# Layer norms of an audio tower: half of the tiles scaled by ScalarE, gamma and beta in the eviction, weights turned beside the double norm

**Profiler page.** How to read it: one execution, slowest core, us unless ns; L and a number is a source line. 1 busy time by engine, 2 the same in 40 slices (tenths; PEclk the granted TensorE clock), 3 DMA queues, 4 the chain that set the end, 5 groups by cost and what they waited for, 6 DMA issues and landing times. The chain is left out here.

```text
span 15873.5 us, 534711 instructions
## 1 busy us (share of the span) xinstructions
PE 11876.9 (75%) x229387; PEld 9185.6 (58%) x229387; DVE 9920.1 (62%) x25205; ACT 6812.4 (43%) x17929; POOL 2710.7 (17%) x2025
## 2 busy tenths in 40 slices
PE   5614786887477388888888878888898876858887
PEld 4512475666355266666666656666676665735554
DVE  6561156777610677777777767777777744438875
ACT  3100124665121277777777733333333331336652
POOL 0008700000178022222222211111111100000001
PEclk9555557888587599999999978888998887969986
DMA  0312331001443311111111122222222272168863
GB/s 23 108 32 44 47 72 49 22 22 32 103 85 43 97 32 30 30 32 30 30 31 30 30 57 54 51 53 51 53 49 57 52 193 64 39 209 250 252 179 74
DMA packets 1828998, 1107.69 MB, mean 70 GB/s; under 512 B 1097198, under 2 KB 1751441, under 8 KB 1808657
## 3 DMA queue, kind: packets, MB, share of 16 engines
q1 hardware_dynamic: 1599239, 1015.52, 25.7%
q0 software_dynamic: 227328, 57.19, 2.6%
HBM read 585.55 MB, written 484.53 MB: 67 GB/s over the span
## 5 line engine op out<-in xcount | busy, mean ns | idle before, releaser
L3021 PE MATMUL recur_acc<-recur_R,recur_E 128*32 128x128 f32 x49152 | 1540.8, 278 | 48.3 <-issue 39.6
L3021 PEld LDWEIGHTS recur_acc<-recur_R,recur_E 128*32 128x32 f32 x49152 | 1346.1, 112 | 131.1 <-issue 109.0
L2543 ACT ACTIVATE delta_B0l<-delta_pS 64x256 f32<-64x256 f32 x1968 | 744.0, 378 | 543.4 <-PE delta_pS L2403 502.2
L3089 DVE TENSOR_TENSOR recur_pr<-recur_K,recur_e 124x64 f32<-124x64 f32 (+31 forms) x1024 | 751.8, 734 | 217.0 <-ACT recur_e L2963 171.1
L2543 ACT ACTIVATE delta_B1l<-delta_pS 64x256 f32<-64x256 f32 x1968 | 743.8, 378 | 272.6 <-PE delta_pS L2403 245.0
L2963 ACT ACTIVATE recur_e<-recur_H,recur_mx 124x64 f32<-124x64 f32 x1008 | 350.8, 348 | 1128.8 <-DVE recur_mx L3116 1128.5
L2566 POOL TENSOR_TENSOR delta_QK<-delta_QK,delta_mx 128x512 f32<-128x512 f32 x369 | 384.6, 1042 | 2572.7 <-DVE delta_mx L2644 2572.7
L2403 PE MATMUL delta_pM<-delta_B 64*64 64x128 f32 x7872 | 557.0, 279 | 277.1 <-DVE delta_Z L2604 177.2
L3094 DVE TENSOR_REDUCE recur_dot<-recur_pr 124x1 f32<-124x64 f32 (+31 forms) x1024 | 737.0, 720 | 34.1
L3115 DVE SCALAR_TENSOR_TENSOR recur_H<-recur_acc,recur_rm,recur_H 124x64 f32<-124x64 f32 (+1 forms) x1536 | 436.3, 284 | 503.3 <-PE recur_acc L3030 461.3
L2403 PE MATMUL delta_pM<-delta_B1l 64*64 64x128 f32 (+1 forms) x11808 | 707.3, 258 | 40.7 <-ACT delta_B1l L2546 36.8
(11 more groups left out here) (638 smaller groups left out, 34870.4 us busy)
## 6 DMA issues: line engine op xcount, KB each, us to landing
scr<-rel_BD SPq DMA_DIRECT2D x128, 1288.0 KB
rel_sc<-scr SPq DMA_DIRECT2D x128, 861.0 KB
xnT<-ln_xT SPq DMA_DIRECT2D x64, 492.0 KB, 3.0
kr<-delta_QK SPq DMA_DIRECT2D x492, 64.0 KB
ur<-delta_Uf SPq DMA_DIRECT2D x492, 64.0 KB, 2.5
zz<-delta_Z SPq DMA_DIRECT2D x492, 64.0 KB, 2.4
recur_K<-kr SPq DMA_DIRECT2D x64, 448.0 KB
recur_H<-zz SPq DMA_DIRECT2D x64, 448.0 KB
```

The lines of the kernel that those rows point to most:

```text
L2543: ins = nc.scalar.activation(new[h, :, 0, :], pS[k][HALF[1 - x], 0:4, :], ACT.Copy)
L3021: nc.tensor.matmul(acc[a][32 * q:32 * q + 32, 0:2 * FD].rearrange("p (w d) -> p w d", w=2), E[a][:, EQ * q + 32 * j:EQ * q + 32 * j + 32], ...
L3089: V.tensor_tensor(pr[0:cp, 0:n, :], K[a][0:cp, r0:r0 + n, :], e[a][0:cp, None, :].to_broadcast([cp, n, FD]), ALU.mult).then_inc(s_own[a], 1)
```

**Starting point.**

| what | us |
|---|---|
| median of three executions | 15862.0 |
| the profiled execution's own time | 15874.96 |
| its span in the profile | 15873.5 |
| VectorE busy, 1964 to 2047 (ln2), of 83 | 71.34 |
| VectorE busy, 3949 to 4040 (ln3), of 91 | 71.81 |
| VectorE busy, 5163 to 5353 (ln4), of 190 | 178.95 |
| VectorE busy, 5355 to 5403 (weights turned), of 48 | 6.39 |
| VectorE busy, 13030 to 13119 (ln6), of 89 | 71.64 |
| VectorE busy, 13943 to 14029 (ln7), of 86 | 71.31 |
| ScalarE: one root of 123x8 / one eviction of 128x492 in ln4 | 0.301 / 0.580 |

**Computes.**

```
def _layernorm(x, axis=-1, eps=1e-05):
    m = jnp.mean(x, axis=axis, keepdims=True)
    v = jnp.var(x, axis=axis, keepdims=True)
    return (x - m) / jnp.sqrt(v + eps)

def _L2_attn_ref(x, W_slow, W_out, ln_gamma, ln_beta):
    mu = x.mean(-1, keepdims=True)
    var = x.var(-1, keepdims=True)
    normed = (x - mu) / jnp.sqrt(var + 1e-05) * ln_gamma + ln_beta
    qkvb = (normed @ W_slow.T).reshape(slen, bsz, H, 5 * D + 2)
    ...
    out = hs.reshape(slen, bsz, H * D) @ W_out.T
    return x + out
```

**Modification.** VectorE scales four tiles of a group and ScalarE the other four, with the reciprocal root as scale and minus the mean times it as bias; for that VectorE computes the shift. In the double norm the split is two and six, for both norms; gamma and beta become scale and bias of the eviction of the turned tile, where they stand one per partition; buffers go from five to eight, and the second norm runs one to three groups behind. The setup step with its barrier goes from all norms. The weight stage becomes a class that the double norm calls: GpSimd issues its 49 loads and 3 stores, TensorE transposes four tiles at a time between the norm's groups, VectorE copies them.

```diff
...
+class SlowBeside:
+    GROUPS = 7
+    FIRST = 8
+    def __init__(self, nc, c, W, dst, Wout, dst_out):
+        self.nc, self.c, self.W, self.dst, self.Wout, self.dst_out = nc, c, W, dst, Wout, dst_out
+        self.NR = 5 * KW // 128
...
+    def allocate(self, st):
+        self.w = st.sb("sw_w", [128, self.NR + 1, D])
+        self.wt = st.sb("sw_wt", [D, self.NR + 1, 128])
+        self.wo = st.sb("sw_wo", [D, 4, 128])
+        self.wot = st.sb("sw_wot", [128, 4, D])
+        self.tp = [st.ps(f"sw_tp{i}", [D, 4, 128]) for i in range(2)]
...
+    def gpsimd(self, pool):
+        nc, NR, W = self.nc, self.NR, self.W
+        HR = 5 * FD + 2
+        src_kind = [0, 1, 3, 2, 4]
+        for n in range(NR):
+            kind, hp = divmod(n, 4)
+            for a in range(2):
+                r = (2 * hp + a) * HR + src_kind[kind] * FD
+                nc.gpsimd.dma_start(self.w[a * FD:(a + 1) * FD, n, :], W[r:r + FD, :]).then_inc(self.s_in, 16)
+        for hd in range(FH):
+            r = hd * HR + 5 * FD
+            nc.gpsimd.dma_start(self.w[2 * hd:2 * hd + 2, NR, :], W[r:r + 2, :]).then_inc(self.s_in, 16)
+        nc.gpsimd.dma_start(self.wo[:], self.Wout.rearrange("o (c k) -> o c k", c=4)).then_inc(self.s_in, 16)
+        pool.wait_ge(self.s_cp, self.GROUPS)
+        nc.gpsimd.dma_start(self.dst[:, 0:5 * KW], self.wt[:, 0:NR, :].rearrange("p n k -> p (n k)")).then_inc(self.s_out, 16)
+        nc.gpsimd.dma_start(self.dst[:, 5 * KW:PROJ], self.wt[:, NR, 0:2 * FH]).then_inc(self.s_out, 16)
+        nc.gpsimd.dma_start(self.dst_out[:, :, :], self.wot[:]).then_inc(self.s_out, 16)
+        pool.wait_ge(self.s_out, 48)
+    def tensor(self, pe, q):
+        i = q - self.FIRST
+        if not 0 <= i < self.GROUPS:
+            return
+        nc, NR, ident = self.nc, self.NR, self.c.ident
+        if i == 0:
+            pe.wait_ge(self.s_in, 16 * (2 * NR + FH + 1))
+        if i >= 2:
+            pe.wait_ge(self.s_cp, i - 1)
+        tp = self.tp[i % 2]
+        if i < 5:
+            for k in range(4):
+                ins = nc.tensor.transpose(tp[:, k, :], self.w[:, 4 * i + k, :], ident[:])
+        elif i == 5:
+            ins = nc.tensor.transpose(tp[:, 0, 0:2 * FH], self.w[0:2 * FH, NR, :], ident[0:2 * FH, 0:2 * FH])
+        else:
+            for k in range(4):
+                ins = nc.tensor.transpose(tp[:, k, :], self.wo[:, k, :], ident[:])
+        ins.then_inc(self.s_tp, 1)
+    def vector(self, dve, q):
+        i = q - self.FIRST
+        if not 0 <= i < self.GROUPS:
+            return
+        V, NR = self.nc.vector, self.NR
+        dve.wait_ge(self.s_tp, i + 1)
+        tp = self.tp[i % 2]
+        if i < 5:
+            ins = V.tensor_copy(self.wt[:, 4 * i:4 * i + 4, :], tp[:])
+        elif i == 5:
+            ins = V.tensor_copy(self.wt[:, NR, 0:2 * FH], tp[:, 0, 0:2 * FH])
+        else:
+            ins = V.tensor_copy(self.wot[:], tp[:])
+        ins.then_inc(self.s_cp, 1)
+def ln_stage(nc, c, name, src, dst, dstT, second=None, beside=None):
+    twice = second is not None
+    NG, NB = NT // CT, 8 if twice else 5
+    XA = 6 if twice else 4
+    XD = CT - XA
     with Stage(nc, name) as st:
         h = [st.sb(f"h{q}", [HT, CT, D]) for q in range(NB)]
         xT = [st.sb(f"xT{q}", [D, CT, HT]) for q in range(NB)]
         stats = [st.sb(f"stats{q}", [HT, CT, 6]) for q in range(NB)]
         mv = [st.sb(f"mv{q}", [HT, CT, 2]) for q in range(NB)]
         rstd = [st.sb(f"rstd{q}", [HT, CT]) for q in range(NB)]
+        shift = [st.sb(f"shift{q}", [HT, CT]) for q in range(NB)]
...
-            gb = st.sb("gb", [HT, 2, D])
-            z = [st.sb(f"z{q}", [HT, CT, D]) for q in range(2)]
-            s_z = st.sem("z_ready")
+        if twice:
+            gb = st.sb("gb", [D, 2])
+            z = [st.sb(f"z{q}", [HT, CT, D]) for q in range(3)]
+            zstats = [st.sb(f"zstats{q}", [HT, CT, 6]) for q in range(2)]
...
-        with st.step() as block:
-            @block.sync
-            def _(sp):
-                if second is not None:
-                    for k in range(2):
-                        sp.dma_start(gb[:, k, :], wide(second[k], HT)).then_inc(s_w, 16)
-                    sp.wait_ge(s_w, 32)
-            @block.vector
-            def _(dve):
-                V.memset(epsc[:], EPS).then_inc(s_own, 1)
-                dve.wait_ge(s_own, 1)
...
                 for q in range(NB):
                     load(q)
+                if twice:
+                    for k in range(2):
+                        sp.dma_start(gb[:, k:k + 1], second[k].rearrange("(p a) -> p a", a=1)).then_inc(s_w, 16)
                 for q in range(NG):
                     if dst is not None:
                         sp.wait_ge(s_x, q + 1)
+                        sp.wait_ge(s_xa, q + 1)
                         for p in SPLIT:
                             sp.dma_start(tiles(dst, q)[p], h[q % NB][p]).then_inc(s_st[q % NB], 16)
-                    if dstT is not None:
-                        sp.wait_ge(s_cp, 2 * (q + 1))
-                        sp.dma_start(dstT[:, q * (CT * HT):(q + 1) * (CT * HT)], xT[q % NB][:].rearrange("p a d -> p (a d)")).then_inc(s_st[q % NB], 16)
+                    sp.wait_ge(s_cp, 2 * (q + 1))
+                    sp.dma_start(dstT[:, q * (CT * HT):(q + 1) * (CT * HT)], xT[q % NB][:].rearrange("p a d -> p (a d)")).then_inc(s_st[q % NB], 16)
                     if q >= 1 and q - 1 + NB < NG:
                         sp.wait_ge(s_st[(q - 1) % NB], PER * ((q - 1) // NB + 1))
                         load(q - 1 + NB)
...
+            if beside:
+                @block.gpsimd
+                def _(pool):
+                    beside.gpsimd(pool)
             @block.vector
             def _(dve):
                 own = Chain(dve, s_own)
-                def statistics(q):
-                    n, k = q // NB, q % NB
-                    dve.wait_ge(s_in[k], 32 * (n + 1))
+                own(V.memset(epsc[:], EPS))
+                def measure(x, stat, m, done):
                     for t in range(CT):
-                        V.bn_stats(stats[k][:, t, :], h[k][:, t, :]).then_inc(s_own, 1)
+                        V.bn_stats(stat[:, t, :], x[:, t, :]).then_inc(s_own, 1)
                     own.n += CT
                     dve.wait_ge(s_own, own.n)
                     for t in range(CT):
-                        ins = V.bn_aggr(mv[k][:, t, :], stats[k][:, t, :])
-                    ins.then_inc(s_mv[k], 1)
+                        ins = V.bn_aggr(m[:, t, :], stat[:, t, :])
+                    ins.then_inc(done, 1)
+                def statistics(q):
+                    k = q % NB
+                    dve.wait_ge(s_in[k], 32 * (q // NB + 1))
+                    if q >= NB:
+                        dve.wait_ge(s_xa, q - NB + 1)
+                    measure(h[k], stats[k], mv[k], s_mv[k])
                 def scale(q):
                     k = q % NB
                     dve.wait_ge(s_sq, q + 1)
                     own(V.reciprocal(rstd[k][:], rstd[k][:]))
-                    for t in range(CT):
+                    V.scalar_tensor_tensor(shift[k][:].unsqueeze(2), mv[k][:, :, 0:1], -1.0, rstd[k][:].unsqueeze(2), ALU.mult, ALU.mult).then_inc(s_sh, 1)
+                    for t in range(XD):
                         ins = V.tensor_scalar(h[k][:, t, :], h[k][:, t, :], mv[k][:, t, 0:1], rstd[k][:, t:t + 1], ALU.subtract, ALU.mult)
                     ins.then_inc(s_x, 1)
                 def statistics_z(q):
-                    k = q % NB
                     dve.wait_ge(s_x, q + 1)
-                    for t in range(CT):
-                        V.bn_stats(stats[k][:, t, :], h[k][:, t, :]).then_inc(s_own, 1)
-                    own.n += CT
-                    dve.wait_ge(s_own, own.n)
-                    for t in range(CT):
-                        ins = V.bn_aggr(mv[k][:, t, :], stats[k][:, t, :])
-                    ins.then_inc(s_vz, 1)
+                    dve.wait_ge(s_xa, q + 1)
+                    if q >= 2:
+                        dve.wait_ge(s_za, q - 1)
+                    measure(h[q % NB], zstats[q % 2], zmv[q % 2], s_vz)
                 def scale_z(q):
-                    k = q % NB
+                    k = q % 2
                     dve.wait_ge(s_qz, q + 1)
-                    if q >= 2:
-                        dve.wait_ge(s_tp, 2 * (q - 1))
-                    own(V.reciprocal(rstd[k][:], rstd[k][:]))
-                    for t in range(CT):
-                        V.scalar_tensor_tensor(z[q % 2][:, t, :], h[k][:, t, :], mv[k][:, t, 0:1], gb[:, 0, :], ALU.subtract, ALU.mult).then_inc(s_own, 1)
-                    own.n += CT
-                    dve.wait_ge(s_own, own.n)
-                    for t in range(CT):
-                        ins = V.scalar_tensor_tensor(z[q % 2][:, t, :], z[q % 2][:, t, :], rstd[k][:, t:t + 1], gb[:, 1, :], ALU.mult, ALU.add)
+                    if q >= 3:
+                        dve.wait_ge(s_tp, 2 * (q - 2))
```

(76 more changed lines are left out.)

**Effect.** The kernel now needs 0.66% less time.

The changed kernel took 15758.74 us (median of four runs, 15752.70 to 15767.93) against 15862.97 us before (median of four). The ratio is 0.9934, 95% interval 0.9922 to 0.9946: 104 us less. The profiled execution took 15767.93 us, its span is 15766.2 us (15873.5 before).

The account below looks back on a forecast made before the run. VectorE's work was taken to bound the double norm. Its 73 us and the weight stage's 47.7, with the single norms at zero, were called 119 us, giving 15743 us; range 15705 to 15775.

Parts of the forecast that it names:

- The double norm: Double norm ln4: less VectorE work saves 5.0 us a group, some 80 over 16 groups; net 73 us with setup.
- the way in and out of the longer pipeline: Double norm: a pipeline two steps longer was to give back 8 us of the gain.
- The weights: Stage that turned the weights, alone after the double norm: its work moves under the norm, so 47.7 us go.
- The rival that GpSimd's weight loads would hold up the double norm: Double norm: loses the 5 us a group VectorE is relieved of (80); with longer loop 15887 us; no separate chance.
- ScalarE has room: Double norm: ScalarE's twelve tiles of about 0.3 us, roots and evictions take about 5 us a group, below VectorE's 6.4.
- The single norms cost nothing in sum: Four single norms: longer load loop's loss and the setup steps that go, 2.5 us each, put at zero together.
- the 4.7 to 5.3 that were named: Single norms: loop of load, statistics and eviction gives 4.7 to 5.3 us against 4.5, load issued about 1.3 us later.
- A rival in the prediction: Four single norms: longer load loop holds them up by 1 us a group (64); with GpSimd's loads 15887 us; no separate chance.

**Why the prediction came out right, and which of its terms did not.**

The forecast was 15743 us, between 15705 and 15775; the kernel took 15758.74 us. The main cause is the double norm with the turning of the weights, which fell from 242.80 to 127.53 us. VectorE's work was the norm's time, 11.39 us a group; ScalarE's scalings are worth 41.3 us of the fall, the weight stage that moved under the norm 43.0 us net, and the rest, about 31 us, is left to gamma and beta in the eviction, the eight buffers and the longer pipeline together.

- **The double norm, forecast 73 us less with its setup.** Without the weights beside it, it took 122.55 us against 195.06 before (5160.30 to 5355.36), 72.5 us less; the setup step in front of it gave 6.6 us more, and carrying the weights cost 5.0 us: 74.1 us. Term by term the period gave 16 x 5.10 = 81.6 us (80 forecast), the way in and out of the longer pipeline took back the 9.1 us that are missing to 72.5 (8), the weights 5.0 (4) and the setup step returned 6.6 (5). That VectorE's work was the norm's time before held; that it would still be so after did not, as the third point shows. With all scalings back on VectorE the stage was 41.3 us longer, so that is ScalarE's part; the other 31.2 of the 72.5 us are what is left to the fold of gamma and beta into the eviction, eight buffers and the longer pipeline. These were not run apart, but the period fits the fold: VectorE has one pass of 2.19 us fewer, and without ScalarE's help a group took 8.97 us against 11.39, VectorE being busy nearly throughout in both.
- **The weights, forecast 47.7 us.** A stage of 47.7 us stood alone between the norm and the delta stage; put back alone it took 47.9 us. Held. The rival that GpSimd's weight loads would hold up the double norm, priced at 80 us, did not come; the 5.0 us that carrying the weights cost lie almost wholly at the norm's end (4.7).
- **ScalarE has room: failed.** Twelve tiles of about 0.3 us, with roots and evictions, were to give about 5 us a group (these terms add up to 5.4), below VectorE's 6.4. No run shows 0.3 us for such a tile. Back to back in the double norm the scalings of 123x128, with scale and bias from memory, start 0.385 us apart, so twelve take 4.61 us and not 3.6; a row of one reads 0.52 us there and 0.48 in the single norms. Two evictions with gamma and beta take 1.30 us from start to next start (0.78 by the row, 0.58 before), two roots 0.38. ScalarE needs 6.29 us a group and sets the period; VectorE did one in 6.05. So the forecast put ScalarE some 1.3 us too low and VectorE 0.35 too high, and it was luck that the period came out so near: 6.29 for 6.4. On these ScalarE costs, the Trainium skill, "ScalarE: Activation LUTs", What ACT_TABLE_LOAD costs, gives 186 ns plus 0.833 ns an element, about 93 ns more for each operand that is a pointer per partition, and an overlap of about 93 ns back to back; the estimate worked out from it is 479 ns for this scaling and 386 ns from start to start. The trace agrees: the median over the first norm's scalings in all five stages is 479 ns, and the starts in the double norm are 385 ns apart, though the rows there are longer, 506 and 516 ns at the median.
- **The single norms cost nothing in sum: failed by 17.7 us, its mechanism held.** The prediction saw that with five buffers the loop of load, statistics and eviction binds once ScalarE's scalings stand ahead of the eviction, and put the loss at about the 10 us that the setup steps return. The setup steps returned 9.5 us, the loop took 27.2. The delay is the whole 1.65 us of the four scalings, not 1.3: the load goes out 5.65 us into its pair of groups instead of 4.02. Two groups take 5.65 + 5.18 = 10.83 us, 5.4 each, just past the 4.7 to 5.3 that were named. Against 4.5 us that range alone means 13 to 51 us over the 64 groups of the four stages. The 10 us also counted on ln3 and ln6, where the DMA engines were taken as full, to lose nothing more; they lost 5.1 and 5.9 us, their DMA share falling from 0.98 and 0.94 to 0.92 and 0.87. A rival in the prediction had priced the longer loop at 64 us. That it is the loop is shown twice: with the eviction moved ahead of the scalings the four stages together became 26.4 us shorter than changed, and with eight buffers instead of five 64.3 us shorter, ln2 running at VectorE's 3.55 us a group without a wait. With the scalings back on VectorE each was within 0.7 us of before. On this sign the Trainium skill, "Perfetto Trace Analysis", Optimization Strategy, says that the same gap repeating on the engine that should be saturated can mean too few buffers; here the gap of 3.2 us on VectorE in every second group went with three more.

So the miss of 16 us is nearly the single norms' 17.7 us: the other two terms add up to 120.7 us, which the forecast rounded down to 119, and measured 74.1 + 47.7 = 121.8.

**What to carry to other kernels.**

Before work is moved off a busy engine, look at what the engine that takes it does next: work put ahead of an eviction delays the store and the load behind it, and with few buffers that delay comes back as a wait on the engine that was relieved. Count the loop from one load's issue to the next use of its buffer against the new, shorter period, since buffers that just sufficed at 4.5 us a group do not at 3.5. Where the wait for loads repeats every group or two, try the order of the evicting engine and more buffers before anything else.

**What was not expected of the hardware.**

- Scaling a small tile is dearer on ScalarE than on VectorE: with scale and bias from memory a row of 123x128 reads 0.48 us in the single norms, on VectorE 0.34; back to back they start 0.39 and 0.26 us apart.
- GpSimd's issue of 49 loads (0.65 us each) and their transfers ran in the first 30 us of the double norm (5157.10 to 5186.52), beside a VectorE at work, and the first two intervals between the second norm's roots stayed as they were: 7.12 and 6.06 us with the loads, 7.12 and 6.07 with the weights in a stage of their own.
- With eight buffers ln3 and ln6 stop at 276 and 279 GB/s with the DMA share at 1.01 and 0.99: there the load and the two stores of each group set the time, not VectorE, which is busy for 56 us of 87 or 88.
